# Row-maximum jobs in batches during the key projection, and in turn with the scores in the cross-attention

**Profile.** One profiled execution on the slowest core, in us unless ns is written; L12 is line 12 of the kernel. 1 busy time (PEld: TensorE's weight loads), 2 busy tenths in 40 slices (PEclk: granted clock), 3 DMA queues, 4 the chain that ended last, 5 costly groups with the idle time before them and its releaser, 6 DMA issues. The chain is left out here.

```text
span 785.0 us, 15760 instructions
## 1 busy us (share of the span) xinstructions
PE 699.8 (89%) x6372; PEld 393.6 (50%) x6372; DVE 479.4 (61%) x816; ACT 386.4 (49%) x540; POOL 75.3 (10%) x129
## 2 busy tenths in 40 slices
PE   7969999998999999999999999999698786289993
PEld 4634333344444444444444444454456554289993
DVE  4737787784888888888888888810462576210001
ACT  3322322225666666666666667689126662123221
POOL 2181091000000000000000000000240000200001
PEclk9988999998999999999999999999899999579997
DMA  7692588425323333423423421000295000275412
GB/s 220 177 250 82 161 211 202 113 62 148 82 62 72 82 72 62 85 63 68 92 64 69 82 56 28 2 2 3 83 342 149 1 2 2 91 278 176 154 53 68
DMA packets 55172, 79.86 MB, mean 102 GB/s; under 512 B 8441, under 2 KB 38649, under 8 KB 55097
## 3 DMA queue, kind: packets, MB, share of 16 engines
q1 hardware_dynamic: 50880, 70.04, 33.4%
q0 software_dynamic: 4224, 8.85, 4.8%
HBM read 61.57 MB, written 17.30 MB: 100 GB/s over the span
## 5 line engine op out<-in xcount | busy, mean ns | idle before, releaser
L425 DVE TENSOR_REDUCE wq<-bank 128x1 f32<-128x512 f32 x480 | 302.7, 684 | 75.4 <-PE bank L556 74.7
L379 ACT ACTIVATE probs<-score_a 128x1024 f32<-128x1024 f32 x128 | 131.1, 1024 | 104.7 <-PE score_a L664 103.5
L672 PE MATMUL bank<-probs,values 128*17 128x256 f32 x2048 | 136.6, 384 | 0.2 <-ACT probs L379 0.2
L379 ACT ACTIVATE probs<-score_b 128x1024 f32<-128x1024 f32 x128 | 130.3, 1018 | 3.6 <-PE score_b L664 2.9
L556 PE MATMUL bank<-kst,qst 64*128 64x512 bf16 x352 | 109.8, 386 | 15.7 <-DMA kst<-k_parts 6.3
L672 PEld LDWEIGHTS bank<-probs,values 128*17 128x17 f32 x2048 | 47.7, 97 | 55.8 <-ACT probs L379 17.8
L615 PE MATMUL score_a<-wv,probs 128*128 128x256 f32 x256 | 75.3, 412 | 0.0
L604 PE MATMUL bank<-probs,wk 128*128 128x512 f32 x128 | 67.6, 647 | 5.6 <-DMA bk<-in_L_xattn_bk 5.6
L556 PEld LDWEIGHTS bank<-kst,qst 64*128 64x128 bf16 x352 | 27.3, 94 | 74.5 <-DVE wq L425 47.2
L664 PE MATMUL score_a<-qst,kst 64*128 64x256 bf16 (+1 forms) x768 | 60.1, 275 | 3.2 <-ACT probs L379 2.0
L664 PE MATMUL score_b<-qst,kst 34*128 34x256 bf16 (+1 forms) x768 | 60.5, 271 | 0.4
(11 more groups left out here) (199 smaller groups left out, 721.8 us busy)
## 6 DMA issues: line engine op xcount, KB each, us to landing
w<-in_L_ffn_W SPq DMA_DIRECT2D x19, 1024.0 KB, 6.3
k_parts<-parts SPq DMA_DIRECT2D x32, 384.0 KB, 4.9
kst<-k_parts SPq DMA_DIRECT2D x48, 192.0 KB, 3.3
probs<-in_ctx SPq DMA_DIRECT2D x16, 512.0 KB, 4.9
kst<-k_parts SPq DMA_DIRECT2D x48, 128.0 KB, 3.9
kst<-k_parts POOLq DMA_DIRECT2D x16, 192.0 KB, 5.3
kst<-k_parts SPq DMA_DIRECT2D x48, 64.0 KB, 3.6
kst<-k_parts POOLq DMA_DIRECT2D x16, 128.0 KB, 6.4
```

The lines of the kernel that those rows point to most:

```text
L379: act.activation(probs[r][:].rearrange("p h n -> p (h n)"), scores[u % 2], ACT.Exp).then_inc(s_ex, 1)
L425: v.reduce_max(maxes[:, k, c:c + 1], job_bank(job, m), AXX).then_inc(s_jd, 1)
L672: mm = pe.matmul(acc[32 * j:32 * j + D + 1, :], values[:, i // GROUPS * UNITS + u, i % GROUPS * HG + j, :], probs[u % len(probs)][:, j, :] ...
```

**Old kernel.**

| What | Time |
|---|---|
| TensorE busy over the span | 699.8 us (89%) |
| VectorE busy over the span | 479.4 us (61%) |
| ScalarE busy over the span | 386.4 us (49%) |
| TensorE busy, 98 to 137 us (projection with jobs) | 39.0 of 39.0 us |
| VectorE busy, 98 to 137 us | 31.0 of 39.0 us |
| TensorE busy, 216 to 491 us (pairs with jobs) | 261.6 of 275.0 us |
| VectorE busy, 216 to 491 us | 234.7 of 275.0 us |
| VectorE split of a key chunk, three operations | 1.21, 0.68 and 1.22 us |
| A row maximum on VectorE, alone; start to start when two follow | 0.69 us; 0.61 us |

**Reference program.**

```python
qh = (q @ Wq.T + bq).reshape(B, Nq, H, D).transpose(0, 2, 1, 3)
kh = (k @ Wk.T + bk).reshape(B, Nkv, H, D).transpose(0, 2, 1, 3)
vh = (v @ Wv.T + bv).reshape(B, Nkv, H, D).transpose(0, 2, 1, 3)
scale = D ** (-0.5)
attn = jax.nn.softmax(jnp.einsum('bhqd,bhkd->bhqk', qh, kh) * scale, axis=-1)
out = jnp.einsum('bhqk,bhkd->bhqd', attn, vh)
...
return out @ Wo.T + bo
```

**Patch.** In chunks 5 to 14, the 9 or 10 jobs of a chunk are issued in three batches (after each half of the key product and after half of the value product) over a ring of four banks: banks 0 and 1 and both halves of `score_b`. VectorE takes the first two batches ahead of the split's first operation and the third behind it. In the attention, the jobs of a pair are cut into two, one and the rest: two ahead of the first unit's scores, one between the two units' scores, the rest behind the second. The ring there stays at three banks.

```diff
-        head_bank = score_b[:, 0:2, :].rearrange("p a n -> p (a n)")
+        head_banks = side[0:2] + [score_b[:, 2 * i:2 * i + 2, :].rearrange("p a n -> p (a n)") for i in range(2)]
...
+        HEAD_JOBS = HEAD_MAX + 2
+        HEAD_PLACES = 3
+
+        def head_jobs_at(n, place):
...
+            first, count = HEAD_MAX * a // chunks, HEAD_MAX * b // chunks - HEAD_MAX * a // chunks
+            return range(first + count * place // HEAD_PLACES, first + count * (place + 1) // HEAD_PLACES)
...
+        def body_jobs_at(pair, place):
 
             n = MAX_JOBS - HEAD_MAX
-            return range(HEAD_MAX + n * min(step, STEPS) // STEPS, HEAD_MAX + n * min(step + 1, STEPS) // STEPS)
+            a = HEAD_MAX + n * min(pair, JOB_PAIRS) // JOB_PAIRS
+            b = HEAD_MAX + n * min(pair + 1, JOB_PAIRS) // JOB_PAIRS
+            cuts = (a, min(a + 2, b), min(a + 3, b), b)
+            return range(cuts[place], cuts[place + 1])
...
+        def job_bank(job):
+
+            return head_banks[job % 4] if job < HEAD_JOBS else side[(job - HEAD_JOBS) % 3]
+
+        def job_before(job):
+
+            return job - 3 if job < HEAD_JOBS else job - 2 if job >= HEAD_JOBS + 3 else 0
...
@@ VectorE, projection @@
-                a, b = head_range(n)
-                lots = [a, min(a + 4, b), min(a + 6, b), min(a + 8, b), b]
-                jobs[0] = max_jobs(jobs[0], range(lots[step], lots[step + 1]))
+                for place in ((0, 1), (2,), (), ())[step]:
+                    jobs[0] = max_jobs(jobs[0], head_jobs_at(n, place))
...
@@ TensorE, a job @@
-                if job >= 3:
-
-                    pe.wait_ge(s_jd, job - 2)
-                pe.matmul(job_bank(job, m), qst[i % QBUFS][0][own, slot, half * P:(half + 1) * P],
+
+                wait_past(pe, s_jd, job_before(job))
+                pe.matmul(job_bank(job), qst[i % QBUFS][0][own, slot, half * P:(half + 1) * P],
...
@@ TensorE, projection @@
-                        head_jobs(h * KT + k)
+                    head_jobs(h)
...
-                        head_jobs(KT * KT + j * KT + k)
+                    if j == CT // 2 - 1:
+                        head_jobs(2)
...
@@ TensorE, pairs @@
+                    n = i * PAIRS + pair
+                    if pair == 1 and i > 0:
+                        out_job(job_before(job), job_bank(job), i)
+                        job += 1
                     for h in range(2):
+                        job = max_jobs(job, body_jobs_at(n, h))
                         u = 2 * pair + 2 + h
                         if u < UNITS:
                             unit_scores(i, u)
                         elif i + 1 < NG:
                             unit_scores(i + 1, u - UNITS)
...
-                        step = 2 * (i * PAIRS + pair) + h
-                        job = max_jobs(job, body_range(step))
-                        if step == STEPS + 1:
-                            job = shift_jobs(job, MAX_JOBS, NG - 1)
+                    job = max_jobs(job, body_jobs_at(n, 2))
+                    if n == JOB_PAIRS + 1:
+                        job = shift_jobs(job, NG - 1)
```

More of the change, by code:

```diff
@@ L189, in cross_attention @@
         PAIRS = UNITS // 2
-        STEPS = 2 * (PAIRS * (NG - 1) - 3)
-        def head_range(n):
+        JOB_PAIRS = PAIRS * (NG - 1) - 3
+        HEAD_JOBS = HEAD_MAX + 2
+        HEAD_PLACES = 3
+        def head_jobs_at(n, place):
             chunks = NCHUNK - 1 - HEAD_CHUNK
@@ L196, in head_range @@
             b = max(0, min(chunks, n - HEAD_CHUNK + 1))
-            return HEAD_MAX * a // chunks, HEAD_MAX * b // chunks
-        def body_range(step):
+            first, count = HEAD_MAX * a // chunks, HEAD_MAX * b // chunks - HEAD_MAX * a // chunks
+            return range(first + count * place // HEAD_PLACES, first + count * (place + 1) // HEAD_PLACES)
+        def body_jobs_at(pair, place):
             n = MAX_JOBS - HEAD_MAX
-            return range(HEAD_MAX + n * min(step, STEPS) // STEPS, HEAD_MAX + n * min(step + 1, STEPS) // STEPS)
+            a = HEAD_MAX + n * min(pair, JOB_PAIRS) // JOB_PAIRS
+            b = HEAD_MAX + n * min(pair + 1, JOB_PAIRS) // JOB_PAIRS
+            cuts = (a, min(a + 2, b), min(a + 3, b), b)
+            return range(cuts[place], cuts[place + 1])
         def shift_due(m):
             return m // GJOBS - 1 if m >= GJOBS and m % GJOBS == SHIFT_LAG - 1 else None
-        def job_bank(job, m):
-            return head_bank if job % 3 == 2 and m < HEAD_MAX else side[job % 3]
+        def job_bank(job):
+            return head_banks[job % 4] if job < HEAD_JOBS else side[(job - HEAD_JOBS) % 3]
+        def job_before(job):
+            return job - 3 if job < HEAD_JOBS else job - 2 if job >= HEAD_JOBS + 3 else 0
         def of_job(m):
@@ L424, in max_job @@
                 dve.wait_ge(s_job, job + 1)
-                v.reduce_max(maxes[:, k, c:c + 1], job_bank(job, m), AXX).then_inc(s_jd, 1)
+                v.reduce_max(maxes[:, k, c:c + 1], job_bank(job), AXX).then_inc(s_jd, 1)
             def make_shift(job):
@@ L433, in make_shift, with shift_job @@
                                        op0=ALU.mult, op1=ALU.subtract).then_inc(s_sh, 1)
-            def shift_job(job, m, i, r):
+            def shift_job(job, i, r):
                 row = HROWS * r + 2 * D
@@ L439, in shift_job @@
                 v.tensor_copy(qst[i % QBUFS][1][row:row + 2, :, :].rearrange("p h n -> p (h n)"),
-                              job_bank(job, m)[row:row + 2, :]).then_inc(s_jd, 1)
+                              job_bank(job)[row:row + 2, :]).then_inc(s_jd, 1)
             def max_jobs(job, some):
@@ L450, in max_jobs @@
                         for r in range(2):
-                            shift_job(job, m, shift_due(m), r)
+                            shift_job(job, shift_due(m), r)
                             job += 1
@@ L515, in _ @@
                 for pair in range(PAIRS):
-                    for h in range(2):
-                        if pair == 1 and h == 0 and i > 0:
-                            out_job(job, side[job % 3], i - 1)
-                            job += 1
-                        step = 2 * (i * PAIRS + pair) + h
-                        job = max_jobs(job, body_range(step))
-                        if step == STEPS + 1:
[L523 to L526, removed]
+                    n = i * PAIRS + pair
+                    if pair == 1 and i > 0:
+                        out_job(job, job_bank(job), i - 1)
+                        job += 1
+                    for place in range(3):
+                        job = max_jobs(job, body_jobs_at(n, place))
+                    if n == JOB_PAIRS + 1:
+                        for r in range(2):
+                            shift_job(job, NG - 1, r)
+                            job += 1
+            out_job(job, job_bank(job), NG - 1)
             dve.wait_ge(s_ot, 1)
@@ L552, in max_job, with shift_job, shift_jobs @@
                     pe.wait_ge(s_kq_first[i][q] if i < 2 else s_kq[i % 2][q], 16 * KEY_LOADS * max(1, i // 2))
-                if job >= 3:
-                    pe.wait_ge(s_jd, job - 2)
-                pe.matmul(job_bank(job, m), qst[i % QBUFS][0][own, slot, half * P:(half + 1) * P],
+                wait_past(pe, s_jd, job_before(job))
+                pe.matmul(job_bank(job), qst[i % QBUFS][0][own, slot, half * P:(half + 1) * P],
                           kst[i % 2][0][own, slot, c * CHUNK:(c + 1) * CHUNK], start=True, stop=True).then_inc(s_job, 1)
-            def shift_job(job, m, r):
+            def shift_job(job, r):
                 row = HROWS * r + 2 * D
-                pe.wait_ge(s_jd, job - 2)
+                wait_past(pe, s_jd, job_before(job))
                 for a in range(4):
-                    mm = pe.matmul(job_bank(job, m)[row:row + 2, a * P:(a + 1) * P], shift[:, 2 * a + r, :],
+                    mm = pe.matmul(job_bank(job)[row:row + 2, a * P:(a + 1) * P], shift[:, 2 * a + r, :],
                                    identb[:, :], start=True, stop=True)
                 mm.then_inc(s_job, 1)
-            def shift_jobs(job, m, i):
+            def shift_jobs(job, i):
                 pe.wait_ge(s_sh, i + 1)
                 for r in range(2):
-                    shift_job(job, m, r)
+                    shift_job(job, r)
                     job += 1
@@ L582, in max_jobs @@
                     if shift_due(m) is not None:
-                        job = shift_jobs(job, m, shift_due(m))
+                        job = shift_jobs(job, shift_due(m))
                 return job
@@ L589, in project @@
                 s = n % CTX_BUFS
-                first, last = head_range(n)
-                places = 3 * KT * CT // 2
                 def head_jobs(place):
-                    count = last - first
-                    jobs[0] = max_jobs(jobs[0], range(first + count * place // places, first + count * (place + 1) // places))
+                    jobs[0] = max_jobs(jobs[0], head_jobs_at(n, place))
```

(2 more changed lines are left out.)

**After the run.** Faster: a run takes 7.4% less time than it did.

The kernel after took 731.87 us (median; executions from 727.54 to 736.76), the kernel before 791.16 us in the same comparison. The ratio is 0.9258, with a 95% interval of 0.9193 to 0.9323: 59 us or 7.4% faster. The profiled execution after took 735.99 us, at the upper end of its spread, and its span is 734.3 us against 785.0 us.

The account below looks back on a forecast made before the run. It took TensorE to bound projection chunks 5 to 14, and TensorE and VectorE to wait in turns in the pairs. 790 - 19 (projection) - 27 (pairs) = 744 us, 8 in 10 between 729 and 764 us.

Parts of the forecast that it names:

- VectorE was starved: Attention pairs: VectorE waited 0.38 us a pair for job matmuls; with two, one and one it stops starving.
- TensorE's own sequence: Attention pairs: values 1.1 us, two scores 0.46 us each, jobs and breaks need about 2.7 us; VectorE's floor about 2.5 us.
- the pairs without jobs: Attention: the nineteen pairs without jobs stay as they were.
- The rival that the jobs ahead of the scores would wait for banks and hold up the scores: Pairs lose 0.3 us each, VectorE's new order eats the projection's gain: about 823 us; slower was given 0.04.
- fewer breaks: Projection chunks: three batches leave three breaks of 9.6, so 6.6 breaks of 0.20 us go, 1.3 us a chunk.
- The term for jobs inside a batch: Projection chunks: jobs inside a batch follow faster, 0.2 us for most instead of 0.31 us, another 0.7 us a chunk.
- the 9.0 us a chunk that the prediction gave as its need: Projection, VectorE: 9.6 maxima at 0.61 us plus the split's 3.1 us, against some 9.8 us on TensorE.
- Everything behind them stays: Behind the attention pairs: everything there stays as before, with no gain or loss counted.

**Why the prediction was right in its direction and its range, and where its terms missed.**

The prediction was 744 us with a range of 729 to 764 us: 19 us from the projection and 27 us from the pairs. The measured 731.9 us lies inside, near the low end. That it does is in part luck: the pairs gave 10 us more than forecast, and two losses that it did not foresee, in the projection and behind the pairs, took some of the gain back. With the first of them removed the kernel took 726.2 us, below the range.

- **Main cause.** Most of the gain is the order of the pairs: their fourth job no longer holds TensorE up, and VectorE no longer runs dry (6.5 us of waiting in 224 us of pairs instead of 35.5 us in 275 us). With that order alone and the old projection the kernel took 756.6 us instead of 790.8 us. The projection's batches alone gave 766.2 us. The two gains, 34.2 and 24.6 us, add up to the whole.
- **Pairs: VectorE was starved, as said; the size missed.** The prediction put a pair after at 2.7 us because TensorE's own sequence was estimated so, and gave 0.25 us for each pair. A pair with four jobs fell from 2.92 to 2.48 us. That step failed: with each of VectorE's maxima in the pairs taken over half the keys only, TensorE's sequence measured 2.42 us, and VectorE, not TensorE, sets the 2.48 us with four maxima at 0.62 us. The value products took 0.99 us where 1.1 us was put, and the four jobs 0.51 us where some 0.68 us was left for jobs and breaks. The pair stage gave 37 us in the traces, not 27; 35.8 us of it lie in the 89 pairs with four jobs, and the pairs without jobs stayed, as said.
- **Pairs: the mechanism, more exactly.** With three banks a pair's fourth job must wait until the first has been read, about 1.15 us after that job was issued. The prediction had VectorE run dry because the jobs stood close together, and did not name this wait. Before, only one unit's scores lay between them, so TensorE stood for half a microsecond and still had the other unit's scores to do between the values and the next job. The new order puts the scores of both units between the first and the fourth job, where they cost nothing. Pairs with only three jobs and no other work took 2.41 us before and 2.41 us after. "Maxima first" is not what pays: with two jobs ahead of the scores and two between them, but none behind the second, the pair was 2.92 us again and the kernel took 768.9 us. The rival that the jobs ahead of the scores would wait for banks and hold up the scores did not come about: ahead of its job matmuls TensorE stood only 1.6 us in 224 us of pairs.
- **Projection: breaks right, jobs mis-sized.** The prediction took 1.3 us a chunk from fewer breaks (the switch from fp32 matmuls to jobs and back), and 0.7 us from faster jobs inside a batch, for a chunk of 9.8 us; for ten chunks these terms make 20 us, and it put 19. Breaks of 0.20 us, ten reduced to three, are 1.4 us; but ten jobs fell from 3.1 us to three batches of 0.53 us, 1.5 us less. A ten-job chunk went from 12.05 to 9.09 us. The term for jobs inside a batch was half of what it should be, because neighbours on different row halves of TensorE run side by side: the prediction quoted 0.22 us for two such jobs together and still counted 0.2 us for each. With most neighbours put on the same half, a batch of four took 0.75 us instead of 0.53 us and a chunk 9.3 to 9.7 us. Little is left there: VectorE was busy 9.93 of 10 us from 95 to 105 us, close to the 9.0 us a chunk that the prediction gave as its need. The Trainium skill, "TensorEngine Tiling (Array Packing)", section "Key Properties", says that such tiles load weights and multiply independently of each other, and that a change of the tiling mode drains the engine. The traces agree with the first by 0.53 against 0.75 us; the 0.20 us that each break costs fits the second, but no run changes the mode alone.
- **Projection: a loss that was not seen coming.** The traced gain of the projection was 19.9 us, close to the forecast 19, but by two misses that offset each other. Some 30 us were won, and 9.84 us were lost in two chunks to a wait that did not exist before, and in part to the lower clock that followed it: ScalarE waited 8.1 us for a store of key parts. In chunks of 9.1 us the stores and context loads meet the key loads of the next head groups more densely; the DMA engines were full from 95 to 125 us, and one store of the key parts took 18.5 us to land, against at most 14.6 us before. With three quarters of one head group's key loads held back until later chunks were stored, the wait was gone, chunks 5 to 15 took 108.5 us instead of 116.9 us, and the kernel took 726.2 us. The prediction had looked at VectorE and TensorE in the projection, not at the DMA engines, though the windows of before already showed them 86% busy from 98 to 137 us. The Trainium skill, "DMA: Bandwidth & Descriptors", section "Issuing engines are not separate DMA queues", says that transfers run on the same 16 engines and interleave whichever engine issues them. The traces agree: a store issued by SyncE took up to 18.5 us to land beside the loads issued by GpSimd, and at most 9.6 us with these spread out.
- **"Everything behind them stays" did not hold in the traces.** The part behind the last exponential took 242.7 us instead of 236.5 us at the same work. Over it TensorE's mean granted clock was 0.86 instead of 0.90; why it was lower is open.

The whole gain by medians, 59 us, is larger than the 50.7 us between the two traces, since the profiled execution was one of the longer ones.

**What to carry to other kernels.**

Where two engines hand buffers round in program order, look for the instruction that waits for a buffer, and put independent work of the waiting engine ahead of it: moving one unit's scores between the first and the fourth job was worth 0.44 us of a 2.92 us pair, while moving jobs ahead of the scores alone was worth nothing. Short matmuls on different row halves belong together, and away from full-height fp32 matmuls. When a stage gets a quarter faster, add up its DMA traffic at the new pace before counting the gain.

**What was not expected of the hardware.**

After the store wait TensorE's granted clock fell. The engine had stood idle for 5.29 us, made three jobs, and then four key matmul instructions took 3.6 us (128.81 to 132.41 us) where they take 1.9 us otherwise: the granted clock from 125 to 135 us is 0.66, in part the lower of its levels (1.2 of 2.4 GHz). With the loads spread it stays at 1.00 there. So part of the 9.84 us is the clock and not the wait.

The latent attention behind the pairs, which the change does not touch, also ran in part at the low clock after. Windows after (stretch and length, then busy us and count of TensorE, weight loads, VectorE, ScalarE and GpSimd, then TensorE's granted clock, the DMA engines' share and GB/s):

```profile
542.00:552.00 10.00, 7.74 (x56) 5.59 (x56) 3.12 (x6) 7.12 (x18) 0.00 (x0) 0.66 0.04 16
552.00:562.00 10.00, 10.00 (x70) 6.75 (x68) 2.58 (x5) 4.80 (x11) 0.00 (x0) 0.50 0.00 0
```

And the same part before, 56 us later:

```profile
598.00:608.00 10.00, 7.82 (x68) 5.53 (x69) 3.69 (x7) 5.33 (x15) 0.00 (x0) 0.83 0.09 30
608.00:618.00 10.00, 7.28 (x94) 5.17 (x87) 5.99 (x10) 6.17 (x15) 0.00 (x0) 1.00 0.00 0
```

The ten us from 552 us on ran wholly at the lower level, behind a stretch in which TensorE was busy 7.74 of 10 us. The part behind the last exponential took 241 to 243 us in all six traces with two jobs ahead of the first scores, and 236.5 us in both with the old order. Over that whole part VectorE was busy 79.8 us both before and after and ScalarE 77.8 and 77.9 us, but TensorE 191.4 instead of 182.4 us, at a mean granted clock of 0.86 instead of 0.90. With the new pairs behind the old projection it is 0.86 as well, and with the old pairs behind the new projection 0.90, so it goes with the order in the pairs. What lowers the clock there was not isolated. The executions of after near 727.5 us have a mean granted clock of 0.95, those near 736 us one of 0.936; whether the former miss this stretch or the store wait is not known.
